# Part of the loads and stores on ScalarE's queue, sums over partitions at later places, and the mean taken off ahead of the residual, in a DCT kernel with group norm

## The edit

SyncE no longer issues everything: ScalarE's queue issues the loads of groups 1 and 3 and of pairs 3 and 5 at the start, and later the store of every fourth group, four groups after it; the group beside it is stored by SyncE alone. GpSimd adds the corner term to x before the residual, one group at a time, so a store waits for the residual alone. The last group's residual and store are made in two halves. Chains from the fifth on begin seven groups ahead (five before), their sums over partitions stand four and two groups ahead (three and two before), and the fourth chain has the quick places of the first three.

```diff
--- before.py
+++ after.py
@@ -42,24 +42,28 @@
 SPLIT_RING = 3
 STAGE2_LAG = 2
 RESIDUAL_LAG = 2
-MEAN_LAG = RESIDUAL_LAG + 2
 T_GAIN = 64.0
 D_GAIN = 64.0
 
 
 FIRST_BATCHES = (BATCH // 2, BATCH // 2)
-FIRST_CHAINS = (-4, 0, 5)
+FIRST_CHAINS = (-4, 0, 5, 11)
 QUICK_PLACES = {(0, 2): [0], (1, 0): [1, 2, 3, 4], (1, 2): [5, 6, 7, 8], (2, 0): [9], (2, 1): [10, 11, 12, 13, 14]}
-CHAIN_PLACES = {(0, 2): [0], (1, 1): [1, 2], (1, 2): [3, 4], (2, 1): [5, 6, 7, 8], (3, 1): [9], (3, 2): [10, 11, 12],
-                (4, 0): [13, 14]}
+CHAIN_PLACES = {(0, 2): [0], (2, 1): [1, 2], (2, 2): [3, 4], (4, 1): [5, 6, 7, 8], (5, 2): [9], (6, 0): [10, 11, 12],
+                (6, 2): [13, 14]}
 FIRST_STATS = {-4: (0, 4), -3: (4, 5), -2: (5, 6), -1: (6, 6), 0: (6, 8), 1: (8, 9), 2: (9, 11), 3: (11, 13), 4: (13, 15),
-               5: (15, 17), 6: (17, 18), 7: (18, 20), 8: (20, 22), 9: (22, 23), 10: (23, 24)}
-TOTAL_PLACES = (2, 3)
-ROOT_PLACE = 4
-FIRST_ROOTS = (0, 3, 8)
-CHAIN_AHEAD = 5
+               5: (15, 17), 6: (17, 18), 7: (18, 20), 8: (20, 22), 9: (22, 23), 10: (23, 24), 11: (24, 25), 12: (25, 27),
+               13: (27, 28), 14: (28, 30), 15: (30, 31), 16: (31, 32)}
+TOTAL_PLACES = (3, 5)
+ROOT_PLACE = 6
+FIRST_ROOTS = (0, 3, 8, 14)
+CHAIN_AHEAD = 7
 STATS_AHEAD = CHAIN_AHEAD + BATCH
 SINGLE_LOADS = 4
+ACT_FIRST_LOADS = (1, 3)
+ACT_FIRST_PAIRS = (3, 5)
+ACT_STORES = 4
+ACT_STORE_LAG = 4
 CHAIN = 15
 RATES = 4
 
@@ -145,7 +149,9 @@
         tl_done = sem("tl_done")
         y_done = sem("y_done")
         added = sem("added")
-        out_done = sem("out_done")
+        mean_off = sem("mean_off")
+        y_first_half = sem("y_first_half")
+        last_half = sem("last_half")
 
         block = ctx.enter_context(nc.Block())
 
@@ -173,20 +179,39 @@
 
         chain_starting = {chain_first(m): m for m in range(len(FIRST_CHAINS), len(sizes))}
 
+        def stores_into(s, until):
+            each = 2 if (s * PAIR + 1) % ACT_STORES == ACT_STORES - 1 else 1
+            return each * (until // RING) + (1 if until == groups and s == RING // PAIR - 1 else 0)
+
+        def load(issuer, g):
+            s = slot(g) // PAIR
+            if inside(g - RING):
+                issuer.wait_ge(stored[s], stores_into(s, g) * 16)
+            issuer.dma_start(
+                x_ring[:, s * PAIR:(s + 1) * PAIR, :].rearrange("p g (i w) -> p (g i) w", w=P),
+                pairs_in[g // PAIR],
+            ).then_inc(loaded[s], 16)
+
+        def load_one(issuer, g):
+            first = g % PAIR * IMAGES
+            issuer.dma_start(
+                x_ring[:, slot(g), :].rearrange("p (i w) -> p i w", w=P),
+                pairs_in[g // PAIR][:, first:first + IMAGES, :],
+            ).then_inc(first_loaded[g], 16)
+
+        def store_part(issuer, g, first=0, images=IMAGES):
+            s, i = slot(g) // PAIR, g % PAIR * IMAGES + first
+            issuer.wait_ge(*((last_half, 1) if first + images < IMAGES else (added, g + 1)))
+            issuer.dma_start(
+                pairs_out[g // PAIR][:, i:i + images, :],
+                x_ring[:, slot(g), first * P:(first + images) * P].rearrange("p (i w) -> p i w", w=P),
+            ).then_inc(stored[s], 16)
+
         @block.sync
         def _(sp):
-            def load(g):
-                s = slot(g) // PAIR
-                if inside(g - RING):
-                    sp.wait_ge(stored[s], turn(g) * 16)
-                sp.dma_start(
-                    x_ring[:, s * PAIR:(s + 1) * PAIR, :].rearrange("p g (i w) -> p (g i) w", w=P),
-                    pairs_in[g // PAIR],
-                ).then_inc(loaded[s], 16)
-
             def store(g):
                 s = slot(g) // PAIR
-                sp.wait_ge(out_done, g // PAIR + 1)
+                sp.wait_ge(added, g + 1)
                 sp.dma_start(
                     pairs_out[g // PAIR],
                     x_ring[:, s * PAIR:(s + 1) * PAIR, :].rearrange("p g (i w) -> p (g i) w", w=P),
@@ -194,26 +219,26 @@
 
             def step(g):
                 if g % PAIR == PAIR - 1:
-                    if inside(g):
+                    if inside(g) and g % ACT_STORES == ACT_STORES - 1:
+                        if g != groups - 1:
+                            store_part(sp, g - 1)
+                    elif inside(g):
                         store(g)
                     ahead = g + LOAD_AHEAD + 1 - PAIR
-                    if inside(ahead):
-                        load(ahead)
-
-            def load_one(g):
-                first = g % PAIR * IMAGES
-                sp.dma_start(
-                    x_ring[:, slot(g), :].rearrange("p (i w) -> p i w", w=P),
-                    pairs_in[g // PAIR][:, first:first + IMAGES, :],
-                ).then_inc(first_loaded[g], 16)
+                    if inside(ahead) and ahead // PAIR not in ACT_FIRST_PAIRS:
+                        load(sp, ahead)
 
             sp.dma_start(dct[:, :], dct_t).then_inc(dct_loaded, 16)
             for g in range(SINGLE_LOADS):
-                load_one(g)
-            for g in range(SINGLE_LOADS - LOAD_AHEAD, groups + RESIDUAL_LAG):
+                if g not in ACT_FIRST_LOADS:
+                    load_one(sp, g)
+            for g in range(SINGLE_LOADS - LOAD_AHEAD, groups):
                 step(g)
+            store_part(sp, groups - 2, 0, IMAGES)
+            store_part(sp, groups - 1, 0, IMAGES // 2)
+            store_part(sp, groups - 1, IMAGES // 2, IMAGES // 2)
             for s in range(RING // PAIR):
-                sp.wait_ge(stored[s], groups // RING * 16)
+                sp.wait_ge(stored[s], stores_into(s, groups) * 16)
 
         @block.vector
         def _(dve):
@@ -282,19 +307,28 @@
                                                           in1=root[:, 1, 0:n], op0=ALU.mult, op1=ALU.mult)
                 elif step == 14:
                     if batch >= RATES:
-                        dve.wait_ge(out_done, starts[batch - RATES + 1] // PAIR)
+                        dve.wait_ge(mean_off, starts[batch - RATES + 1])
                     last = nc.vector.scalar_tensor_tensor(out=dc_shift[:, b, 0:n], in0=rstd[:, 0:n], scalar=-dc_of_ones * T_GAIN,
                                                           in1=mean[:, 0:n], op0=ALU.mult, op1=ALU.mult)
                 last.then_inc(chain_done, 1)
 
             def residual(g):
-                s, (m, b, i) = slot(g), place_in_batch(g)
+                m, _, i = place_in_batch(g)
                 if i == 0:
                     dve.wait_ge(chain_done, (m + 1) * CHAIN)
+                dve.wait_ge(mean_off, g + 1)
+                if g == groups - 1:
+                    dve.wait_ge(y_first_half, 1)
+                    residual_part(g, slice(0, BANK)).then_inc(last_half, 1)
                 dve.wait_ge(y_done, g + 1)
-                nc.vector.scalar_tensor_tensor(out=x_ring[:, s, :], in0=y_ps[g % 2][:, :],
-                                               scalar=undo[:, b, i:i + 1],
-                                               in1=x_ring[:, s, :], op0=ALU.mult, op1=ALU.add).then_inc(added, 1)
+                cols = slice(BANK, COLS) if g == groups - 1 else slice(0, COLS)
+                residual_part(g, cols).then_inc(added, 1)
+
+            def residual_part(g, cols):
+                s, (_, b, i) = slot(g), place_in_batch(g)
+                return nc.vector.scalar_tensor_tensor(out=x_ring[:, s, cols], in0=y_ps[g % 2][:, cols],
+                                                      scalar=undo[:, b, i:i + 1],
+                                                      in1=x_ring[:, s, cols], op0=ALU.mult, op1=ALU.add)
 
             def chain_at(g, place):
                 for m in range(len(FIRST_CHAINS)):
@@ -350,7 +384,14 @@
                 act.wait_ge(chain_done, m * CHAIN + 9)
                 nc.scalar.activation(root[:, :, 0:n], var[:, :, 0:n], ACT.Sqrt).then_inc(root_done, 1)
 
+            for g in ACT_FIRST_LOADS:
+                load_one(act, g)
+            for q in ACT_FIRST_PAIRS:
+                load(act, q * PAIR)
             for g in range(groups):
+                stored_now = g - ACT_STORE_LAG
+                if inside(stored_now) and stored_now % ACT_STORES == ACT_STORES - 1:
+                    store_part(act, stored_now)
                 if g in FIRST_ROOTS:
                     take_root(FIRST_ROOTS.index(g))
                 m = chain_starting.get(g - ROOT_PLACE)
@@ -371,20 +412,17 @@
                                         ALU.subtract).then_inc(tl_done, 1)
 
             def take_mean_off(g):
-                s, (m, b, i) = slot(g) - 1, place_in_batch(g - 1)
-                corner = x_ring[0:1, s:s + PAIR, 0:COLS:P]
-                shift = dc_shift[0:1, b, i:i + PAIR]
+                s, (m, b, i) = slot(g), place_in_batch(g)
+                corner = x_ring[0:1, s, 0:COLS:P]
+                shift = dc_shift[0:1, b, i:i + 1]
                 pool.wait_ge(chain_done, (m + 1) * CHAIN)
-                pool.wait_ge(added, g + 1)
```

(24 more changed lines are left out.)

## The program it belongs to

```python
def _gn(v, G=32, eps=1e-5):
    g = v.reshape(B_, G, C_ // G, H_, W_)
    m = mean(g, axis=(2, 3, 4)); s = var(g, axis=(2, 3, 4))
    return ((g - m) / sqrt(s + eps)).reshape(v.shape)

def _L0_conv_ref(x):
    y = einsum('bchw,vw->bchv', x, Wx)
    return einsum('bchv,kh->bckv', y, Wy)

x = x + _L0_conv_ref(_gn(x))
```

## The kernel as it stood

| | |
|---|---|
| time, median of 3 runs | 1708.86 us (1701.4 to 1708.95) |
| the profiled execution: its own time, its span | 1706.9 us, 1705.1 us |
| TensorE (PE) busy, granted clock | 1671.4 us, 98%; 0.993 |
| VectorE (DVE) busy | 1406.0 us, 82% |
| ScalarE (ACT) busy | 1245.3 us, 73% |
| GpSimd (POOL) busy | 1139.0 us, 67% |
| moved by DMA | 540.20 MB, mean 317 GB/s |
| store issue to landing, median | 9.5 us |
| load issue to landing, median | 9.7 us |

### Its profile

One profiled execution on the slowest core, in us unless ns is written; L12 is line 12 of the kernel. 1 busy time (PEld: TensorE's weight loads), 2 busy tenths in 40 slices (PEclk: granted clock), 3 DMA queues, 4 the chain that ended last, 5 costly groups with the idle time before them and its releaser, 6 DMA issues.

```text
span 1705.1 us, 50432 instructions
## 1 busy us (share of the span) xinstructions
PE 1671.4 (98%) x20740; PEld 1660.2 (97%) x20740; DVE 1406.0 (82%) x2513; ACT 1245.3 (73%) x2114; POOL 1139.0 (67%) x773
## 2 busy tenths in 40 slices
PE   6999999999999999999999999999999999999996
PEld 6999999999999999999999999999999999999996
DVE  7888888888888888888888888888888888888873
ACT  4677777777777777777777777777777777777774
POOL 3666666666666666666666666666666666666665
PEclk8999999999999999999999999999999999999998
DMA  9999999999999999999999999999999999999997
GB/s 276 315 322 317 327 315 324 314 323 327 323 318 321 319 308 327 324 330 323 322 319 327 315 326 319 315 321 322 317 324 321 321 323 319 323 320 321 314 309 221
DMA packets 667028, 540.20 MB, mean 317 GB/s; under 512 B 8240, under 2 KB 536752, under 8 KB 666800
## 3 DMA queue, kind: packets, MB, share of 16 engines
q1 hardware_dynamic: 666800, 536.97, 105.7%
HBM read 268.50 MB, written 268.44 MB: 315 GB/s over the span
## 4 chain that ended last, share of the span: by engine, by line
PE 87%; DMA 5%; DVE 3%; SPq 1%; ACT 1%; POOL 1%; issue 1%; POOLq 0%; ACTq 0%; DVEq 0%
PE t_ps L399 50%; PE y_ps L415 12%; PE y_ps L413 12%; PE y_ps L416 12%; DMA x_ring<-x_dram 5%; DVE part_stats L227 2%; PE chain_ps L422 2%; SPq L190 1%; POOL tl L370 1%; DVE x_ring L295 1%; ACT t_sb L344 1%; ACT th L344 1%; SPq L205 0%; POOL x_ring L380 0%; SPq L182 0%
## 5 line engine op out<-in xcount | busy, mean ns | idle before, releaser
L370 POOL TENSOR_TENSOR tl<-t_sb,th 128x1024 f16<-128x1024 f32 x512 | 1094.3, 2137 | 553.0 <-ACT t_sb L344 488.1
L399 PE MATMUL t_ps<-dct,x_ring 128*128 128x128 f32 x8192 | 1035.0, 280 | 7.9 <-DMA x_ring<-x_dram 6.1
L344 ACT ACTIVATE th<-t_ps,inverse 128x512 f16<-128x512 f32 x1024 | 703.9, 687 | 421.6 <-PE t_ps L399 420.9
L399 PEld LDWEIGHTS t_ps<-dct,x_ring 128*128 128x128 f32 x8192 | 960.9, 193 | 8.2 <-issue 6.0
L295 DVE SCALAR_TENSOR_TENSOR x_ring<-y_ps,undo,x_ring 128x1024 f32<-128x1024 f32 x512 | 656.4, 1282 | 232.4 <-PE y_ps L416 231.7
L413 PE MATMUL y_ps<-dh,th 128*128 128x128 f16 x4096 | 712.7, 219 | 1.4 <-DVE x_ring L295 1.4
L416 PE MATMUL y_ps<-dh,tl 128*128 128x128 f16 x4096 | 712.8, 219 | 0.0
L415 PE MATMUL y_ps<-dl,th 128*128 128x128 f16 x4096 | 712.8, 219 | 0.0
L344 ACT ACTIVATE t_sb<-t_ps,inverse 128x512 f32<-128x512 f32 x1024 | 705.0, 689 | 0.0
L227 DVE BATCH_NORM_STATS2 part_stats<-x_ring 128x6 f32<-128x512 f32 x1024 | 649.9, 677 | 29.4 <-DMA x_ring<-x_dram 29.2
L415 PEld LDWEIGHTS y_ps<-dl,th 128*128 128x128 f16 x4096 | 400.9, 98 | 5.9
(11 more groups left out here) (20 smaller groups left out, 136.6 us busy)
## 6 DMA issues: line engine op xcount, KB each, us to landing
out_dram<-x_ring SPq DMA_DIRECT2D x256, 1024.0 KB, 9.5
x_ring<-x_dram SPq DMA_DIRECT2D x254, 0.5 KB, 9.7
x_ring<-x_dram SPq DMA_DIRECT2D x4, 512.0 KB, 6.7
dct<-dct_dram SPq DMA_DIRECT2D x1, 64.0 KB, 1.8
```

The source lines that it names most:

```text
L344: last = nc.scalar.activation(into, t, ACT.Identity, scale=inverse[:, b, 1, i:i + 1])
L370: nc.gpsimd.tensor_tensor(tl[:, g % SPLIT_RING, :], t_sb[:, g % T_RING, :], th[:, g % SPLIT_RING, :], ALU.subtract).then_inc(tl_done, 1)
L399: last = nc.tensor.matmul(t_ps[n % T_BANKS][:, i % (BANK // P) * P:(i % (BANK // P) + 1) * P], x_ring[:, s, i * P:(i + 1) * P], dct[:, :], ...
```

## Expected

TensorE was taken to bound the kernel's middle, with the DMA engines level. Gains of 3.5 + 0.8 + 4.5 less 2 made about 7 us off 1708.86, or 1702 us, range 1693 to 1710.

## Timing with the edit

The kernel needs nearly the same time, 0.41% less.

The changed kernel took 1696.48 us, median of 13 runs (1695.56 to 1698.36), the kernel before 1705.20 us in the 13 runs taken with them (1698.13 to 1708.95). The ratio is 0.9959, with a 95% interval of 0.9948 to 0.9970. The times of before spread over 11 us and those of after over 3 us; that turns out to be part of the result. The profiled execution took 1696.1 us with a span of 1694.2 us, 10.9 us under the one of before.

The account below looks back on a forecast made before the run.

Parts of the forecast that it names:

- the middle: Sums over partitions, from 1000 us on: one more group of slack returns 3 to 4 of TensorE's 5.0 us of waits.
- the head: Start of the kernel: pair 2 lands up to 3.5 us late beside pair 3; 2 us charged after part comes back.
- The tail: End of the kernel: one 1 MB store less (3.6 us), halved last residual and moved corner update (about 1); 4.5 us gained.
- the wait near 63 us: A wait early in the run, near 63 us, of which the sums' new places would give back 0.8 us.
- The strongest way to the other side: Over 1600 us, a second queue lowers the mixed rate from 322 to 318 GB/s, giving about 1718 us; chance of slower 0.08.

## Afterwards

### Why the prediction was right in sum, and what its terms were worth

Forecast were 1702 us with a range of 1693 to 1710, and about 7 us of gain. Measured were 1696.48 us and a ratio of 0.9959. The direction and the range held, but the point was 5.5 us too high, and of the four terms only one had its right size. Of the 5.5 us, 3.7 are the starting point: the forecast was taken off 1708.86 us, the median of 3 runs, and the kernel before took 1705.20 in 13. That only 1.8 us are left beside it is luck in part: in the traces the middle gained 11.6 us where 4.3 were forecast and the head cost 5.8 where 2 were, and the two misses partly cancel.

**The main cause.** The changed kernel is faster because its end is shorter by 5 us and because its sums over partitions no longer hold TensorE up. The second is worth 4.6 us over the run without any shortage of data, and in the one trace of the kernel before in which loads ran short about 7 us more; that the later places are what saved these 7 us is argued and not shown by a run. The first loads put on ScalarE's queue take 5.8 us of the gain away again. Stores on ScalarE's queue bring nothing: with nothing at all on that queue the kernel took 1690.3 us against 1699.4 for the kernel before, better than the change itself, which took 1696.0 beside them.

For the two profiled executions, with the start of GpSimd's split of a group as the clock: head +5.8 us; steady part -4.6 (0.075 us for each batch of 8 groups, as measured over 24 batches without a shortage of data); late waits -7.0 (the kernel before needed 691.7 us from group 300 to 511, and 684.7 at its own pace of 25.96 us a batch); tail -5.15 (from the last split to the end of the span, 15.27 to 10.12). The sum is -10.9, the difference of the spans. Without the late waits it is -3.9, and in a later comparison, in which the kernel before took 1699.4 us, the change measured -3.4 us. That agrees with a kernel before that hardly ran short of data there, but no trace shows it.

**The tail, forecast 4.5 us: right.** It was said that three stores of 1 MB would become two, and that the last residual made in two halves and the corner update (GpSimd's addition of the mean's share, which each store had to wait for) out of the way would give 1 us. Measured 5.15 us. With the corner update ahead of the residual as the only change to the kernel before, 4.6 us of it were there. The rest came with the halves: with them the tail was 10.1 to 10.2 us at the old places and at the new, on one queue and on two, and without them 10.6.

**The head, forecast +2 us: right in mechanism, too small in size.** It was said that pair 2 of the input would land up to 3.5 us late because a second queue runs beside it, and that part of this would come back. It was used 5.8 us late (20.82 us and not 15.01), and next to nothing came back: with the first loads returned to SyncE's queue the kernel took 1691.2 us, 5.3 us less by its last split, and with the stores on SyncE's queue in both kernels the same step was worth about 6.4 us (1696.8 and 1690.3). The 3.5 us assumed equal shares and one pair alongside. In the trace ScalarE's queue took 2.91 MB of the first 5.2, with two single loads of 0.52 MB and two pairs in it, while SyncE's had moved 2.27 MB. So 1.86 MB of the later pairs went ahead of pair 2. As an estimate, at the 291 GB/s of 6 to 20 us that is 6.4 us, of which 0.4 came back as the first load was issued at 0.75 us and not at 1.19. The page DMA: Bandwidth & Descriptors of the Trainium skill, in its section on queues, rings and completion order, says that each DMA engine takes turns between the queues that have work. The trace agrees as far as both queues moved at once; the shares of the bytes were 56 and 44 in 100, not equal, while in packets they were nearer to it, 3003 and 2803.

**The middle, forecast 3.5 + 0.8 us: the mechanism half seen, the size too small.** It was said that the sums would get one more group, 3.2 us, of slack, and that this would give back most of TensorE's 5.0 us of late waits. The slack came, as the lines below show. But the forecast counted only the waits that are listed, and two things were missed. First, the cost of the late waits by the clock of the splits was 7.0 us, while the list had 5.0. Second, the kernel before had a cost in nearly every batch, shortage or not: the second sum over partitions started just after VectorE's reduction for it. Before, from the timeline of one batch (689.1 to 689.8 us), with the last matmul ahead of the sum and the first ones behind it:

```profile
689.05 0.22 DVE L251 TENSOR_REDUCE sum_of_spreads<-part_stats 128x8 f32<-128x64 f32 x1
...
689.24 0.22 PE L416 MATMUL y_ps<-dh,tl 128*128 128x128 f16 x1
689.32 0.30 PEld L422 LDWEIGHTS chain_ps<-sum_of_spreads,ones 128*128 128x128 f32 x2
689.32 0.39 PE L422 MATMUL chain_ps<-sum_of_spreads,ones 128*128 128x8 f32 x2
...
689.57 0.47 PE L399 MATMUL t_ps<-dct,x_ring 128*128 128x128 f32 x2
```

The reduction ends at 689.27 us and TensorE's weight load and matmul start together 0.05 us later. After, the same in one batch (690.2 to 693.9 us):

```profile
690.22 0.22 DVE L276 TENSOR_REDUCE sum_of_spreads<-part_stats 128x8 f32<-128x64 f32 x1
...
693.52 0.22 PE L454 MATMUL y_ps<-dh,tl 128*128 128x128 f16 x1
693.52 0.30 PEld L462 LDWEIGHTS chain_ps<-sum_of_spreads,ones 128*128 128x128 f32 x2
693.58 0.34 PE L462 MATMUL chain_ps<-sum_of_spreads,ones 128*128 128x8 f32 x2
...
693.77 0.36 PE L437 MATMUL t_ps<-dct,x_ring 128*128 128x128 f32 x1
```

The reduction is over 3 us ahead, the weights are loaded 0.06 us ahead of the matmul, and the pair of matmuls takes 0.34 us and not 0.39. From the start of the last matmul ahead of the sum to that of the first behind it, 0.33 us go by before and 0.25 after. That is the 0.075 us by which each batch became shorter, 4.6 us over the run, and no list of waits names it. The places are worth more than that, as the corner update ahead of the residual makes the reduction 0.07 us later still: with that update alone put into the kernel before, the same stretch of TensorE took 0.40 us (689.84 to 690.24), 100 groups took 0.82 us longer, and only 0.9 us of the 4.6 us at the tail were left. The changed kernel with its chains and sums at the old places took 1704.3 us, 4.4 more than before and 8.3 more than with the new ones. The two parts of the change belong together. The 0.8 us of the wait near 63 us did not come: that wait went, but at 76.6 us TensorE then had one of 1.0 us for ScalarE, and from group 0 to group 20 nothing was gained (+5.8 and +5.9 us).

**The late waits** came, in the trace of before, with a shortage of data. The kernel before had a lead of 64 us from the issue of a load to its group's split at the start and 51 at the end, with 24.3 us of waits of VectorE for loads and 5.0 us of TensorE for sums. With the new places and the first loads back on SyncE's queue the lead was down to 57 us by pair 54, VectorE waited 189 us, and TensorE waited 0.6 us for a sum: the new places keep TensorE nearly clear of VectorE's waits. The same waits at the old places were in no later trace, so the two were not set side by side. Nor did the lead fall under 53.8 us in any trace with the new places, where the waits of the kernel before came near 51. That the late start of TensorE, which added 5.4 us to the lead, was needed in the first comparison can't be ruled out: in none of the later runs did the kernel before run as slowly as in its trace, so the 7.0 us were seen only there.

**The strongest way to the other side** was that a second queue would lower the mixed rate. It did not: between 400 and 800 us 323 GB/s were moved against 322. The reverse, that it raises the rate, was a theory of mine after the result, as loads were issued at 6.53 us a pair and not 6.575. It fell: with everything on SyncE's queue the kernel took 1690.3 us, and 1691.2 with the stores shared; loads were issued at 6.506 and 6.502 us a pair, and VectorE waited less for them on the one queue, 58.9 us against 189.0 (one trace each). The page DMA: Bandwidth & Descriptors of the Trainium skill, section on issuing engines not being separate DMA queues, says that DMAs of all issuers end on the same 16 engines, so that a second issuer saves issue time alone. By that rule no gain was to be had from the stores, and 1690.3 us with one queue against 1691.2 with two agree.

### What to carry to other kernels

Where a tensor engine runs a fixed order, look at each small matmul fed by another engine and read the gap from the end of its producer to its start: a gap of 0.05 us in a timeline is a handover without slack, which no list of waits shows and which any delay on the producer turns into a cost in every batch. Keep what is needed first alone in the DMA queues, since a second queue filled with later transfers takes its share from the first bytes, and judge a bundle of edits by a clock that runs through the whole trace, such as the start of one instruction per tile, because a loss at the head and a gain at the tail hide in one number. Before crediting a second queue, run the same kernel with one.

### What the hardware showed that was not expected

Two queues loaded together at the start did not share evenly: ScalarE's had moved 2.91 MB when SyncE's had moved 2.27. Nor was the speed of the DMA a fixed number: where the lead was falling, and so TensorE did not set the pace, pairs were loaded at 6.52 to 6.57 us each in the changed kernel and the one before, and two traces of the changed kernel differ in VectorE's wait for loads, 65.7 us and 0.6. The kernel before, which had no slack left at the end of its trace, moved between 1698.1 and 1709.0 us, while the changed kernel stayed between 1695.5 and 1698.4. That the speed of the DMA is what moved it is likely and not shown, as only one of its executions was traced. ScalarE's issue of a 512 KB store took 0.38 us at the median of 127 and 0.48 at most, and it cost nothing that the pace of groups 200 to 300 shows (323.59 us with it, 323.58 without).
